# Graph attention block on 8 cores: the first projections by head among the score weight products, a shorter first LayerNorm, and a new order on every engine

### What is the reference?

```python
def layernorm(x): ...                       # over the features, eps 1e-5
def _gat_heads(x, adj, W, a):               # x [B,N,F], W [H,F,O], a [H,2O]
    Wh = jnp.einsum('bnf,hfo->bhno', x, W)
    f1 = jnp.einsum('bhno,ho->bhn', Wh, a[:, :O])
    f2 = jnp.einsum('bhno,ho->bhn', Wh, a[:, O:])
    e = f1[:, :, :, None] + f2[:, :, None, :]
    e = jnp.where(e > 0, e, 0.01 * e)
    e = jnp.where(adj[None, None] > 0, e, -1e9)
    attn = jax.nn.softmax(e, axis=-1)
    return jnp.einsum('bhnm,bhmo->bhno', attn, Wh)

h = jnp.maximum(layernorm(x), 0.0)          # x: 64 graphs x 128 nodes x 256 features
h1 = elu(_gat_heads(h, adj, W_heads, a_heads))     # 4 heads of 256
h1 = transpose(h1, (0, 2, 1, 3)).reshape(B, N, 1024)
o = elu(_gat_heads(h1, adj, W_out[None], a_out[None])[:, 0])   # 256 wide
y = relu(o @ w1 + b1) @ w2 + b2 + o
result = x + layernorm(y) * ln_gamma + ln_beta
```

### What was edited?

1. The first projections `Q` are formed one head at a time (eight steps of 256 columns in place of four of 512; two heads still share a bank and one copy), and they stand between the score weight products `wa` and not behind them.
2. The LayerNorm of the first two units is one VectorE operation, (x - mean) * rstd; its ReLU moves into the copy of the transposed result, and the bias is not computed for them.
3. The sum variance + eps is formed per graph and not per unit, in both LayerNorms.
4. The zero products `warm` go from 12, 2 and 1 to 10, 0 and 0; x of unit 1 is loaded before the last of the first two head weights.
5. The order of all steps on TensorE, ScalarE, VectorE and GpSimd is new, with other banks and with some steps on another engine.

```diff
--- before.py
+++ after.py
@@ -30,36 +30,37 @@
 UNITS2 = ((0, 2), (2, 2), (4, 2), (6, 1), (7, 1))
 ALONE = 2
 BY_PE = 2
-WARM = (12, 2, 1)
+WARM = (10,)
 
 
 PE_ORDER = """
-    warm0@0 hT0@0 wT2@1 warm1@2 wT3@2 wa0@3 wa1 wa2 wa3 Q0@4 F0@5 Q1@6 hT1@7 S0@0 hT2@1 F1@2 Q2@3 F2@4 S1@5 Q3@7
-    S2@6 PT0@0 hT3@1 hT4@2 S3@3 PT1@4 F3@5 F4@0 W0@7 W1@1 W2@6 S4@2 PT2@3 W3@4 PT3@5 S5@0 S6@7 G4@2 G5@1 Na0@3 Na1@5
-    PT4@0 S7@7 G6@6 G7@2 G8@4 Nb0 Nb1 W4@1 PT5@7 W5@0 G9@6 G10@2 PT6@4 G11@3 PT7@5 R0@7 W6@1 W7@6 W8@0 W9@4 W10@2
-    W11@7 Na2@3 Nb2 Na3@5 Na4@1 Na5@6 G12@0 G13@4 G14@2 G15@7 P2_0@3 Nb3 O0@0 Nb4 R1@4 Nb5 oT0@2 W12@3 R2@7 P2_1@5
-    W13@4 W14@0 W15@1 P2_2@2 Mb0@6 O1@5 Ma0@7 O2@3 Na6@4 Y0@2 Na7@6 oT1@0 oT2@1 Nb6 Nb7 R3@7 Mb1@5 Ma1@3 R4@2 Ma2@0
-    Y1@1 P2_3@4 P2_4@7 Mb2@6 O3@5 O4@3 Y2@2 oT3@0 oT4@4 warm2@1 Ma3@7 Mb3@1 Mb4@6 Ma4@5 Y3@3 Y4@2
+    warm0@0 hT0@1 wT2@2 Q2@3 wa0@4 hT1@5 wT3@6 Q3 Q6@7 wa1 Q0@0 Q7 wa2 wa3 Q4@1 F0@2 F1@5 hT2@6 S0@4 F2@2 S1@3 Q1
+    hT3@6 Q5 S2@5 F3@4 S3@3 hT4@2 S4@6 PT0@0 S5@4 PT1@5 F4@3 PT2@2 W0@0 W1@1 W2@5 PT3@6 G4@7 G5@4 S6@2 PT4@3 G6@6
+    G7@7 S7@2 PT5@0 G8@3 W3@4 G9@6 W4@7 W5@1 W6@5 G10@0 W7@4 Na0@2 Na1@3 G11@7 PT6@1 Nb0 Nb1 W8@6 Na2@0 W9@7 R0@5
+    PT7@4 G12@1 W10@6 G13@7 W11@5 G14@2 G15@4 Na3@1 Nb2 Nb3 W12@7 W13@2 W14@4 P2_0@6 R1@3 W15@5 O0@7 Na4@3 Na5@6 Nb4
+    P2_1@0 Nb5 Na6@2 oT0@4 R2@7 O1@1 Na7@5 Nb6 Nb7 Mb0@0 R3@3 P2_2@4 oT1@6 Ma0@7 R4@1 O2@0 Y0@3 Mb1@4 P2_3@6 P2_4@7
+    Ma1@1 oT2@2 O3@5 O4@3 Y1@6 oT3@0 Ma2@7 Mb2@1 oT4@4 Ma3@2 Mb3@5 Y2@3 Mb4@6 Ma4@0 Y3@7 Y4@1
 """.split()
 ACT_ORDER = """
-    LNr0 whH2 hTe0 whH3 wTe3 whH1 Fh0 woH1 LNr2 Qe1 Su0 Hh2 Fh1 woH3 Se0 Fh2 Qe2 Su1 LNr3 Se1 Hh4 Qe3 Su2 hTe4 Su3
-    Se2 Fh3 Fh4 Se3 We0 We1 Su4 Wh0 PTe2 PTe3 Se4 We2 Su5 Su6 Wn3 We3 Wh2 PTe4 Su7 Se5 Gh6 Gh7 Se6 Se7 Nh0 PTe5 We4
...
+    hTe0 wTe2 whH2 LNr2 Fh0 Fh1 Qe1 hTe2 Su0 LNr3 Fh2 Su1 Se0 Se1 Fh3 Su2 Su3 Se2 Qe2 Se3 Fh4 Su4 Qe3 Su5 Se4 Wn0
+    Se5 We0 Su6 PTe4 Wn1 Gh5 Gh6 Wn2 Gh7 We1 woH3 Wh0 We2 PTe5 whH3 Wn4 Wh1 We3 Su7 Se6 Wn5 Wh3 We4 We5 Se7 Gh9 Gh11
...
 """.split()
 DVE_ORDER = """
-    LNs0 LNb0 wTe2 LNs1 whL3 LNb1 LNr1 MK0 whH0 waS0 LNs2 Qe0 woH0 LNb2 Fl0 hTe1 woH2 hTe2 Sm0 LNs3 Fl1 LNs4 Sr0
-    LNb3 Fl2 Sm1 LNb4 LNr4 Hh3 Sr1 PTe0 hTe3 Sm2 PTe1 Sm3 Hl2 Sr2 Wn0 Fl3 Fl4 Wn1 Sr3 Wv0 Wv1 Wh1 Sm4 PTl2 Wn2 PTl3
...
+    LNs0 LNr0 LNs1 LNr1 hTe1 wTe3 MK0 whH0 whL0 LNs2 waS0 LNb2 woH0 woL0 Fl0 LNs3 Hh2 Fl1 whH1 LNb3 LNs4 Sm0 Fl2 Sm1
+    hTe3 LNb4 LNr4 Sr0 Qe0 Sr1 Fl3 Sm2 Sm3 hTe4 PTe0 Sr2 Sp2 PTe1 woH1 woH2 Sr3 PTe2 Sm4 PTl2 Hh3 Sm5 Fl4 Sr4 PTe3
...
 """.split()
 POOL_ORDER = """
-    LNp0 whL2 LNp1 whL0 whL1 LNp2 woL0 woL1 woL2 woL3 LNp3 LNp4 Sp0 xb3 Sp1 Hl3 xb2 xb0 Sp2 Hl4 Sp3 xb1 Wl0 Wl1 xb4
-    Sp4 Wl2 Wl3 Sp5 Sp6 Sp7 Wl4 Wl5 Wl6 Wl7 Wl11 ob0 Wl12 Wl13 Wl14 Wl15 ob2 Yp0 Yg0 Yo0 Yp1 ob4 Yg1 Yp2 Yo1 Yp3 Yp4
+    LNp0 LNp1 LNp2 LNp3 whL1 LNp4 whL2 Sp0 Sp1 Hl2 Sp3 Sp4 Hl3 Sp5 woL1 woL2 woL3 Wl0 whL3 Wl1 xb4 Wl3 Wl5 Wl9 ob0
+    Yp0 ob4 Yg0 Yp1 Yo0 Yg1 Yp2 Yo1 Yp3 Yp4
 """.split()
 ORDERS = {"pe": PE_ORDER, "act": ACT_ORDER, "dve": DVE_ORDER, "pool": POOL_ORDER}
 
@@ -285,7 +286,7 @@
 
         def projected_parts(n):
             t, half = divmod(n, 2)
-            return flat(wh1[:, t, half * 2:half * 2 + 2, :]), bank_of[f"Q{n}"][:]
+            return flat(wh1[:, t, half * 2:half * 2 + 2, :]), bank_of[f"Q{2 * n}"][:]
 
         def attended_parts(n):
             t, k = divmod(n, KF)
@@ -323,7 +324,7 @@
             eng.wait_ge(wt_mm, h - BY_PE + 1)
 
         def wait_projected(eng, n):
-            eng.wait_ge(q_mm, q_place[n] + 1)
+            eng.wait_ge(q_mm, max(q_place[2 * n], q_place[2 * n + 1]) + 1)
 
         def wait_attended(eng, n):
             p = n // (KF * GP)
@@ -395,9 +396,9 @@
             load_x(0)
             with nc.allow_non_contiguous_dma("a few score weights for each partition"):
                 sp.dma_start(a_cols[:], a_heads).then_inc(a_loaded, 16)
-            for h in range(BY_PE, H):
-                load_wheads(h)
+            load_wheads(BY_PE)
             load_x(1)
+            load_wheads(BY_PE + 1)
             for h in range(BY_PE):
                 load_wheads_t(h)
             sp.dma_start(adj_i, adj).then_inc(adj_loaded, 16)
@@ -436,7 +437,7 @@
                               "oT": ot_copied, "Ma": ma_relu, "Mb": mb_relu}[stage]
                     name = {"hT": "hTe", "PT": "PTe", "wT": "wTe", "Q": "Qe", "Na": "Nh", "P2_": "P2e", "oT": "oTe", "Ma": "Mae",
                             "Mb": "Mbe"}[stage]
-                    wait_step(pe, copied, f"{name}{n}")
+                    wait_step(pe, copied, f"{name}{n // 2 if stage == 'Q' else n}")
                 elif stage == "R":
                     pe.wait_ge(r_leaky, sum(UNITS2[n]))
                 elif stage != "warm":
@@ -493,13 +494,11 @@
 
             def project_first(n):
 
-                t, half = divmod(n, 2)
+                t, h = divmod(n, H)
                 wait_step(pe, ht_copied, f"hTe{unit_of(UNITS1, t)}")
-                for h in (2 * half, 2 * half + 1):
-                    pe.wait_ge(wheads_loaded[h], 16)
-                psum = free_bank(f"Q{n}")[:].rearrange("p (h o) -> p h o", h=2)
-                whole(psum, [(ht[:, t, k, :], wheads_f.rearrange("p (h k) o -> p h k o", k=KF)[:, 2 * half:2 * half + 2, k, :])
-                             for k in range(KF)]).then_inc(q_mm, 1)
+                pe.wait_ge(wheads_loaded[h], 16)
+                psum = (free_bank(f"Q{n}") if h % 2 == 0 else bank_of[f"Q{n - 1}"])[:, h % 2 * O1:(h % 2 + 1) * O1]
+                whole(psum, [(ht[:, t, k, :], wheads_f[:, h * KF + k, :]) for k in range(KF)]).then_inc(q_mm, 1)
 
             def turn_h(n):
                 first, count = UNITS1[n]
@@ -663,7 +662,7 @@
         @block.scalar
         def _(act):
             def ln_out(n):
-                act.wait_ge(ln_bias, n + 1)
+                act.wait_ge(ln_bias, taker[f"LNb{n}"][1])
                 first, count = UNITS1[n]
                 for b in range(first, first + count):
                     end = act.activation(h_f[:, b, :], x_in[:, b, :], ACT.Relu, bias=nbias1[:, b:b + 1], scale=rstd1[:, b:b + 1])
@@ -671,7 +670,7 @@
 
             def turned_h(n):
                 wait_turned_h(act, n)
-                act.activation(*turned_h_parts(n), ACT.Copy).then_inc(ht_copied["act"], 1)
+                act.activation(*turned_h_parts(n), ACT.Relu if n < GP else ACT.Copy).then_inc(ht_copied["act"], 1)
 
             def score_rows(n):
                 act.wait_ge(f_mm, n + 1)
@@ -680,7 +679,7 @@
             def leaky(t):
                 act.wait_ge(s_mm, t + 1)
                 if t == B - H:
-                    act.wait_ge(q_mm, 2 * GP)
+                    act.wait_ge(q_mm, H * GP)
                 if t >= B - H:
                     wait_step(act, wheads_low, f"whL{t - B + H}")
                 act.activation(z[:, t].rearrange("p a m -> p (a m)"), bank_of[f"S{t}"][:], ACT.Prelu, alpha=LEAKY).then_inc(s_leaky, 1)
@@ -804,7 +803,9 @@
                     dve.wait_ge(s_stats, g + 1)
                     dve.bn_aggr(mv[:, g, :], st[:, g, :]).then_inc(s_aggr, 1)
                 dve.wait_ge(s_aggr, first + count)
-                dve.tensor_scalar(graphs(ve, unit), graphs(mv, unit)[:, :, 1], LN_EPS, None, ALU.add).then_inc(s_var, 1)
+                for g in range(first, first + count):
+                    end = dve.tensor_scalar(ve[:, g:g + 1], mv[:, g, 1:2], LN_EPS, None, ALU.add)
+                end.then_inc(s_var, 1)
 
             def ln_moments(n):
                 dve.wait_ge(x_loaded[n], 16)
@@ -817,8 +818,13 @@
                                          ).then_inc(ln_bias, 1)
 
             def ln_out(n):
-                dve.wait_ge(ln_bias, n + 1)
                 first, count = UNITS1[n]
+                if n < GP:
+                    dve.wait_ge(ln_rstd, n + 1)
+                    dve.tensor_scalar(h_f[:, first, :], x_in[:, first, :], mv1[:, first, 0:1], rstd1[:, first:first + 1], ALU.subtract,
+                                      ALU.mult).then_inc(ln_relu["dve"], 1)
+                    return
+                dve.wait_ge(ln_bias, taker[f"LNb{n}"][1])
                 for b in range(first, first + count):
                     dve.tensor_scalar(h_f[:, b, :], x_in[:, b, :], rstd1[:, b:b + 1], nbias1[:, b:b + 1], ALU.mult, ALU.add
                                       ).then_inc(ln_scaled, 1)
@@ -828,7 +834,11 @@
 
             def turned_h(n):
                 wait_turned_h(dve, n)
-                dve.tensor_copy(*turned_h_parts(n)).then_inc(ht_copied["dve"], 1)
+                place, value = turned_h_parts(n)
+                if n < GP:
+                    dve.tensor_scalar(place, value, 0.0, None, ALU.max).then_inc(ht_copied["dve"], 1)
+                else:
+                    dve.tensor_copy(place, value).then_inc(ht_copied["dve"], 1)
 
             def wheads_a(_):
```

(21 more changed lines are left out.)

### What does the profiler show before the change?

The page is one execution under the profiler, slowest core; times in us unless marked ns, Lnnn a source line. Parts: engine busy times, 40 slices in busy tenths (PEclk is TensorE's granted clock), DMA queues, the critical chain, the costliest instruction groups (busy, mean ns, idle before and its releaser), DMA issues. The chain is left out here.

```text
span 121.3 us, 2185 instructions; the slowest of 8 cores (119.9 to 121.4 us)
## 1 busy us (share of the span) xinstructions
PE 112.3 (93%) x724; PEld 97.0 (80%) x724; DVE 93.5 (77%) x228; ACT 74.0 (61%) x200; POOL 58.3 (48%) x60
## 2 busy tenths in 40 slices
PE   6999999997999999999999999999999999999700
PEld 2379757566899898998999998999999999888500
DVE  4348426999989999999959972887758965589992
ACT  4260218996989969968599614455969257457200
POOL 3143828975999974363525040003145557027640
PEclk9997569999999999999999999999999999999997
DMA  2899998400000000000000000000000000200052
GB/s 48 193 237 281 335 198 214 123 3 0 3 0 0 5 0 0 0 0 0 5 0 0 0 5 0 0 0 3 3 5 0 3 0 0 86 0 5 20 153 86
DMA packets 6587, 6.11 MB, mean 50 GB/s; under 512 B 816, under 2 KB 6448, under 8 KB 6576
## 3 DMA queue, kind: packets, MB, share of 16 engines
q1 hardware_dynamic: 6576, 5.97, 18.1%
HBM read 4.92 MB, written 1.05 MB: 49 GB/s over the span
## 5 line engine op out<-in xcount | busy, mean ns | idle before, releaser
L1097 POOL TENSOR_TENSOR h_l<-elu_out,h_h 128x512 fp32r<-128x512 f32 x13 | 16.9, 1305 | 19.0 <-ACT h_h L783 13.8
L589 PE MATMUL bank<-wout_h,h_h 128*128 128x256 f32 x64 | 18.9, 295 | 0.0
L591 PE MATMUL bank<-wout_h,h_l 128*128 128x256 f32 x64 | 18.1, 283 | 0.0
L590 PE MATMUL bank<-wout_l,h_h 128*128 128x256 f32 x64 | 18.1, 283 | 0.0
L457 PE MATMUL bank<-g_h,wheads_h 128*128 128x256 f32 x48 | 13.9, 289 | 0.0
L458 PE MATMUL bank<-g_l,wheads_h 128*128 128x256 f32 x48 | 13.6, 283 | 0.0
L459 PE MATMUL bank<-g_h,wheads_l 128*128 128x256 f32 x48 | 13.6, 283 | 0.0
L1063 POOL TENSOR_TENSOR rstd<-ve,half_power 128x2 f32<-128x2 f32 (+1 forms) x10 | 7.0, 704 | 13.4 <-DVE ve L807 13.2
L919 DVE SCALAR_TENSOR_TENSOR elu_out<-elu_exp,bank 128x512 f32<-128x512 f32 x16 | 10.7, 682 | 3.4 <-ACT elu_exp L716 3.2
L691 ACT ACTIVATE z<-z,z_shift 128x128 f32<-128x128 f32 x32 | 12.5, 398 | 0.2
L590 PEld LDWEIGHTS bank<-wout_l,h_h 128*128 128x128 f32 x64 | 12.2, 191 | 0.2
(11 more groups left out here) (126 smaller groups left out, 307.8 us busy)
## 6 DMA issues: line engine op xcount, KB each, us to landing
z<-in_L_gnn_W_heads_dram SPq DMA_DIRECT2D x4, 256.0 KB, 6.1
elu_out<-in_L_gnn_W_out_dram SPq DMA_DIRECT2D x2, 512.0 KB, 8.4
x_in<-in_x_dram SPq DMA_DIRECT2D x3, 256.0 KB, 9.6
out_dram<-z SPq DMA_DIRECT2D x3, 256.0 KB, 3.1
z<-in_W_heads_T_dram SPq DMA_DIRECT2D x2, 256.0 KB, 6.1
w_f<-in_L_gnn_w_dram SPq DMA_DIRECT2D x2, 256.0 KB, 9.9
x_in<-in_x_dram SPq DMA_DIRECT2D x2, 128.0 KB, 4.2
ao_all<-in_L_gnn_a_out_dram SPq DMA_DIRECT2D x1, 256.0 KB, 10.8
```

Source lines behind the costliest of these rows:

```text
L589: pe.matmul(psum, h1_h[:, p % 2, head, o, cols], wo_h[:, k, :], start=(k == 0), stop=False)
L590: pe.matmul(psum, h1_h[:, p % 2, head, o, cols], wo_l[:, k, :], start=False, stop=False)
L591: mm = pe.matmul(psum, h1_l[:, p % 2, head, o, cols], wo_h[:, k, :], start=False, stop=(k == KH - 1))
L1097: pool.tensor_tensor(place, value, high_part.bitcast(F32), ALU.subtract).then_inc(done["pool"], 1)
```

### What were the times without the change?

| | before |
|---|---|
| median of 3 runs | 124.02 us (123.89 to 125.23) |
| profiled execution | 123.22 us |
| its span, slowest core | 121.4 us (cores 119.9 to 121.4) |
| TensorE busy | 112.2 us (92%) |
| VectorE busy | 93.8 us (77%) |
| ScalarE busy | 73.7 us (61%) |
| GpSimd busy | 58.3 us (48%) |
| mean granted TensorE clock, core 4 | 0.964 |

### What did the forecast say?

TensorE was taken to bound the kernel. Savings of 3.4 (clock), 0.9 and 0.3 us (fewer zero products) less 1.3 us (chiefly waits for late loads) gave 3.3 us, from 124.0 to 120.7 us, range 118.2 to 123.8 us.

### Faster or slower?

Faster: a run takes 2.9% less time than it did.

| | before | changed |
|---|---|---|
| median of 4 runs each | 124.62 us (123.89 to 125.39) | 120.77 us (120.54 to 121.79) |
| ratio, 95% interval | | 0.971 (0.961 to 0.980) |
| later session, same two kernels | 124.04 us | 121.89 us, ratio 0.978 (0.972 to 0.983) |
| profiled execution | 123.22 us | 121.79 us |
| its span, all cores | 119.9 to 121.4 us | 117.0 to 120.0 us |

The account below looks back on a forecast made before the run.

Parts of the forecast that it names:

- The term for fewer zero products at the start, 0.9 us: At TensorE's start: two zero products fewer, at 0.44 us each, save 0.9 us.
- The clock's term, 3.4 us: TensorE's front, 9 to 18 us: wide projections among the score weight products keep the clock up, saving 3.4 us.
- what TensorE saves at the front arrives at the end: TensorE, busy throughout from 30 to 110 us, passes front savings to the end, unless the new orders open a gap.
- The 0.3 us for the later zero products: Dropping the zero products after the start saves TensorE 0.3 us, as their place is partly waiting.
- Waiting for late loads, 1.3 us: In the front, an earlier TensorE waits for head 0 and 1 weights and the adjacency, 1 to 1.5 us estimated.
- VectorE's time in the middle: From 30 to 50 us VectorE, busy 19.6 of 20 us, may hand back part of the lead.
- The strongest way to a slower kernel: TensorE stalls on second transpose or head 0, clock falls anyway, VectorE late mid-kernel: 125.5 us; slower by over 1%: 0.12.

### Why was the prediction right, and which of its terms were not?

The prediction was 120.7 us (118.2 to 123.8) from a kernel of 124.0 us, and the measured medians are 120.77 us, and 121.89 us in a later session (ratios 0.971 and 0.978 to the kernel before; the forecast is 0.973). The mechanism was the one named, a granted clock that stays up in the front; the terms of the sum were not all the size that was given. The term for fewer zero products at the start, 0.9 us, brought almost nothing, and a loss of about 1.0 us at the end was not in the sum, while a gain of the new orders beyond the clock was not in it either. That the total still came out is in part luck.

**The main cause, shown.** TensorE bounds this kernel. Before the change its granted clock fell to half (1.2 GHz) on every core: within a long run of two-column products on three cores, for 6.8 us (3.4 us of clock lost), and within 2 us behind that run on the other five, for 3.4 us (1.7 us lost). The five had waited 0.4 to 1.4 us for head weights first, the three had not, so idleness is not what lost the clock. With five wide head projections between the two-column products the clock is at 1.00 from 6 to 24 us on all eight cores. The lost clock was 2.3 us on the mean of the cores, and TensorE's last product ends 2.8 us sooner (113.7 and 110.9 us). With only the projections moved back behind the two-column products, the changed kernel took 126.6 us (a ratio of 1.026 to the kernel before), its clock half for 10 us and more; with zero products put in their place, the clock was full on six of eight cores, and the time came back to 123.8 us (0.996) though work had been added. The section "The HAM clock gate" of the Trainium skill's page "TensorE: Matmul & The Clock Gate" has an activity monitor that passes half of the 2.4 GHz pulses unless the array is busy. The traces agree on the half: four float32 instructions of 512 columns took 3.76 us at PEclk 0.50 and 1.88 us at 1.00. But on those three cores the profile has TensorE busy all the time (3.00 of 3.00 us) when its clock falls, so a busy TensorE in the profile is no sign of a full clock.

**The clock's term, 3.4 us: nearly right.** All lost clock on the slowest core was booked as time. In the old kernel with six zero products among the score weight products, one execution held cores that lost 0, 1.7 and 3.4 us of clock. The last two came to the transpose of graph 1 1.6 and 3.3 us later than the first, counted from their first score weight product, and made up 0.3 us of it by their last product, so that 3.4 us of lost clock were worth some 3.0 us. (Their spans, 119.0, 120.4 and 121.6 us, differ by less, as the core that lost 3.4 us had begun 0.35 us ahead.)

**Fewer zero products, 0.9 us at the start: almost nothing.** With twelve in place of ten the changed kernel took 120.2 us, a ratio of 0.975 to the kernel before, where the change itself came to 0.971 and 0.978. The lead, 0.7 us at the first transpose on the mean of the cores, was 0.1 us at the second score weight product. The step "what TensorE saves at the front arrives at the end" failed here: the steps that follow ran longer, and some waited for loads and copies. The 0.3 us for the later zero products were not tried by themselves.

**Waiting for late loads, 1.3 us: about right in kind, wrong in place.** The wait was forecast at the weights of heads 0 and 1 and at the adjacency. For head weights TensorE waits 0.7 us at most in the change (1.0 us when it was run again), whose order takes heads 2 and 3 first. The waits are for x of the third and fourth unit, which VectorE has to reduce first: 0.82 us at the third transpose and 1.28 us at the second score tile on the slowest core, 2.3 us of waits over 0.1 us up to 60 us against 0.7 before. That holds for the slowest cores only: on the mean of the eight cores these waits are 1.4 us against 1.3 us before, as five cores of the old kernel had waited 0.4 to 1.4 us for head weights. VectorE's time in the middle took 0.2 us at most: from 30 to 50 us TensorE is busy 19.77 us against 19.95.

**What the prediction did not have: the end.** TensorE ended 2.8 us sooner (mean of the cores 113.7 and 110.9 us), the spans only 2.0 us (120.6 and 118.6). From VectorE's last operation to the end of the span it is 2.1 to 2.2 us before and 2.6 to 3.7 us after, about 1.0 us more on the mean. This goes with the new orders and not with TensorE's time: it is 2.9 to 3.2 us on the mean in all four other profiled kernels that have them, the one of 126.6 us included, and 2.2 us in both experiments on the old orders. The first store is issued at 109.2 us and not at 103.4, and on the slowest core the last four follow from 114.15 to 117.0 us where they had from 114.15 to 119.2; the two stores of one graph land in 2.3 us (median) in place of 1.8. That stores close behind one another delay the last one is argued from these rows; no run tried it.

**The other parts of the change.** With only the projections moved in the old kernel, three head projections among the score weight products where the change has five, the ratio was 0.995. Five of its cores still lost 1.7 us of clock, four of them with TensorE at work, and on the slowest TensorE stood for 3.15 us, since the old VectorE list waited for x ahead of the score rows. The three cores that kept the clock ended their last product at 112.4 us, 1.3 us before the mean of the old kernel; with six zero products in the old kernel the six cores that kept it ended at 112.1 us, with 1.3 us of zero products in that. In the change it is 110.9 us. So in the old orders a full clock brought 1.3 to 1.6 us, about half of the 2.8 us (the 1.6 after paying for the zero products), and the rest came with the new orders, the place of the other projections, the shorter first LayerNorm, the fewer zero products and the load of x together; their shares stay open. The per-graph variance sums take 0.21 us for two graphs; one operation over two took 0.17 to 0.19 us in four places and 0.36 and 0.50 us in two, and no run tried them alone.

**The slowest core.** The strongest way to a slower kernel that was named, a stall at a fixed place and a clock that falls all the same, did not happen to the change. It did happen to the changed kernel with the projections moved back (two stalls of 0.8 us for copies, the clock at half for 10 us and more, 126.6 us) and to one core of the old kernel with only the projections moved (the 3.15 us, and then a clock of 0.66 from 18 to 21 us). One core of eight is enough to set the time.

### What carries over to other kernels?

Look at the granted clock by windows on every core, not only at the busy time: a PE that is "3.00 of 3.00" busy with two-column products at PEclk 0.50 hides a loss. Put wide products that are needed anyway between runs of narrow ones, and then see that the engines which feed the next step have not put a wait for a late load ahead of it, or the lead is lost there. With eight cores a remedy counts only when it holds on all of them: zero products that held the clock on six of eight cores left the time where it was (a ratio of 0.999). So judge such an experiment by the spans of the cores as well as by the median, and compare cores from one step to another: a head start hides part of a loss in their spans.

### What did the runs show that was not expected?

- Adding work made the kernel faster: fourteen zero products (0.21 us each at full clock) took the changed kernel with its projections moved back from 126.6 us to 123.8 us (ratios 1.026 and 0.996 to the kernel before).
- The PEclk column does not show the slow start. In the first windows it is 1.00, but twelve zero products of 512 columns take 5.30 us, 0.44 us each; among the score weight products of the old kernel with zero products the same two take 0.43 us from start to start, 0.21 us each. In the changed kernel half speed lasts to some 6 us on its slowest core, and ends before 5 us on core 0, whose ten zero products take 3.90 us in place of 4.45. The Trainium skill's page "TensorE: Matmul & The Clock Gate", section "Wait — 56ns, not 53.3ns?", has 426.7 ns for 512 columns cold and 215.7 ns warm; the traces agree (0.43 and 0.21 us). These are the rows, the window of the changed kernel's core 2 and the timeline of core 1 of the old kernel with zero products:

```profile
3.00:6.00 3.00, 3.00 (x10) 1.43 (x9) 1.08 (x4) 0.00 (x0) 0.56 (x1) 1.00 0.63 171
```

```profile
8.69 0.59 PE L655 MATMUL bank<-idle_in 128*128 128x512 bf16 x2
9.12 0.95 PE L465 MATMUL bank<-a_cols,z 128*128 128x2 f32 x8
```

- The clock fell on single cores of the same program in the same execution, by amounts of 1.7 or 3.4 us: eight cores with equal work are not equal in clock.
